# Adding up the softmax exponentials in two operations of 512 elements instead of one of 1024

**Profiler page.** The page is one execution under the profiler, slowest core; times in us unless marked ns, Lnnn a source line. Parts: engine busy times, 40 slices in busy tenths (PEclk is TensorE's granted clock), DMA queues, the critical chain, the costliest instruction groups (busy, mean ns, idle before and its releaser), DMA issues.

```text
span 283.8 us, 3499 instructions
## 1 busy us (share of the span) xinstructions
PE 258.4 (91%) x1136; PEld 156.9 (55%) x1136; DVE 219.0 (77%) x360; ACT 140.7 (50%) x208; POOL 151.9 (54%) x79
## 2 busy tenths in 40 slices
PE   0659969999999999999999999999789999989995
PEld 0647746554454757457665555565345766446851
DVE  3797986978997769856888867987997366895844
ACT  0555255544564755343565556237324685633570
POOL 8296004486669567658636876656676566700000
PEclk9999979999999999999999999999999999999999
DMA  7504010211000131000004010000000000000123
GB/s 267 215 0 109 6 38 18 56 37 40 0 1 3 37 74 40 2 0 1 2 13 98 0 40 0 0 1 3 0 0 2 2 0 0 2 0 0 74 77 148
DMA packets 4625, 9.97 MB, mean 35 GB/s; under 512 B 832, under 2 KB 1024, under 8 KB 4608
## 3 DMA queue, kind: packets, MB, share of 16 engines
q1 hardware_dynamic: 4464, 9.73, 11.6%
q10 hardware_dynamic: 144, 0.01, 0.0%
HBM read 3.42 MB, written 2.10 MB: 19 GB/s over the span
## 4 chain that ended last, share of the span: by engine, by line
PE 68%; DVE 21%; ACT 3%; POOL 3%; issue 2%; DMA 1%; POOLq 1%; ACTq 0%; DVEq 0%
PE ps L959 17%; PE ps L943 9%; PE ps L865 9%; PE ps L944 8%; DVE mx L700 7%; PE ps L813 6%; PE ps L814 6%; PE ps L815 5%; PE ps L876 2%; DVE khl L693 2%; PE ps L920 2%; PE ps L926 2%; POOL esum L469 2%; DMA vec<-vecs 1%; DVE khl L743 1%
## 5 line engine op out<-in xcount | busy, mean ns | idle before, releaser
L469 POOL TENSOR_TENSOR esum<-esum,ex 128x1024 f32<-128x1024 f32 x47 | 113.9, 2423 | 46.5 <-ACT ex L583 44.3
L700 DVE TENSOR_REDUCE mx<-ps 128x1 f32<-128x512 f32 x128 | 82.3, 682 | 26.8 <-PE ps L865 25.8
L583 ACT ACTIVATE ex<-ps 128x1024 f32<-128x1024 f32 x64 | 65.3, 1023 | 64.5 <-PE ps L944 63.9
L959 PE MATMUL ps<-ex,vt 128*64 128x512 f32 x256 | 61.9, 604 | 0.0
L943 PE MATMUL ps<-qhh,khl 128*128 128x512 f32 x128 | 53.3, 416 | 0.0
L944 PE MATMUL ps<-q,k 128*128 128x512 f32 x128 | 50.8, 397 | 0.0
L865 PE MATMUL ps<-khl,qhh 128*128 128x512 f32 (+1 forms) x128 | 46.5, 425 | 3.5 <-DVE mx L700 2.8
L469 POOL TENSOR_TENSOR esum<-ex 128x1024 f32<-128x1024 f32 x8 | 19.2, 2405 | 40.6 <-ACT ex L583 40.6
L865 PEld LDWEIGHTS ps<-khl,qhh 128*128 128x128 f32 (+1 forms) x128 | 22.9, 189 | 24.5 <-DVE mx L700 12.7
L943 PEld LDWEIGHTS ps<-qhh,khl 128*128 128x128 f32 x128 | 24.4, 191 | 17.1 <-issue 10.9
L959 PEld LDWEIGHTS ps<-ex,vt 128*64 128x64 f32 x256 | 15.7, 136 | 29.9 <-issue 24.8
(11 more groups left out here) (125 smaller groups left out, 345.5 us busy)
## 6 DMA issues: line engine op xcount, KB each, us to landing
xs<-x SPq DMA_DIRECT2D x4, 512.0 KB, 5.2
qhh<-qhh SPq DMA_DIRECT2D x16, 128.0 KB, 2.3
k<-khl SPq DMA_DIRECT2D x8, 256.0 KB, 3.4
out<-xs SPq DMA_DIRECT2D x8, 256.0 KB, 2.0
wraw<-w_all SPq DMA_DIRECT2D x1, 640.0 KB, 8.9
wraw<-w_all SPq DMA_DIRECT2D x1, 512.0 KB, 8.0
q<-stage SPq DMA_DIRECT2D x16, 2.0 KB
ww<-ww_all SPq DMA_DIRECT2D x1, 128.0 KB, 8.5
```

Of the source, the lines that this page charges most:

```text
L469: nc.gpsimd.tensor_tensor(e, a, ex[:, g % EXP_BUFS, :], ALU.add).then_inc(summed, 1)
L583: nc.scalar.activation(ex[:, g % EXP_BUFS, :], flat[:, cols(g % 2, 2 * HALF)], ACT.Exp, scale=SCALE).then_inc(exp_done, 1)
L700: nc.vector.tensor_reduce(mx[:, u % 2, j, n:n + 1], w, axis=AX.X, op=ALU.max).then_inc(freed["dve"], 1)
L959: last = nc.tensor.matmul(ps[half(h), ACC, :], vt[:, p // 2, t, c:c + HC], ex[:, g % EXP_BUFS, cols(h)], start=(t == 0), stop=(t == TILES ...
```

**Starting point.**

- time, median of 3 runs (lowest to highest): 285.03 us (284.84 to 285.89)
- profiled execution: own time; span: 285.5 us; 283.8 us
- granted TensorE clock, mean of the span: 0.994
- TensorE matmuls busy: 258.4 us (91%)
- VectorE busy: 219.0 us (77%)
- GpSimd busy: 151.9 us (54%)
- ScalarE busy: 140.7 us (50%)
- chain that ended last, by engine: PE 68%, DVE 21%, ACT 3%, POOL 3%

**Computes.**

```python
q = conv1x1(h_, wq, bq).reshape(b, HEADS, hc, n)      # b 2, HEADS 4, hc 64, n 1024
k = conv1x1(h_, wk, bk).reshape(b, HEADS, hc, n)
v = conv1x1(h_, wv, bv).reshape(b, HEADS, hc, n)
scores = jnp.einsum('bhcn,bhcm->bhnm', q, k) * scale
attn = jax.nn.softmax(scores, axis=-1)
out = jnp.einsum('bhnm,bhcm->bhcn', attn, v)
x = x + conv1x1(out, wo, bo)                           # then _L1_conv_ref(x, ...)
```

**Patch.** Each addition of 128 x 1024 becomes two of 128 x 512, first the columns of one head, then those of the other (`cols(h)` is the slice from 512h to 512h + 512). The waits stand ahead of the first operation as before, the second is issued right behind it without a wait, and it alone raises the semaphore `summed`.

```diff
                     a = ex[:, (g - 1) % EXP_BUFS, :] if t == 1 else e
-                    nc.gpsimd.tensor_tensor(e, a, ex[:, g % EXP_BUFS, :], ALU.add).then_inc(summed, 1)
+                    nc.gpsimd.tensor_tensor(e[:, cols(0)], a[:, cols(0)], ex[:, g % EXP_BUFS, cols(0)], ALU.add)
+                    nc.gpsimd.tensor_tensor(e[:, cols(1)], a[:, cols(1)], ex[:, g % EXP_BUFS, cols(1)],
+                                            ALU.add).then_inc(summed, 1)
```

**Predicted.** TensorE, and VectorE from about 195 to 213 us, were taken to set the pace. 285.0 - 1.2 (stall at 203 us) + 0.4 (fixed costs) + 0.4 (slipping-in at the end) = 284.6 us, range 282.9 to 286.2.

**Effect.** Run time went up by 0.66%.

The kernel with the halves takes 287.49 us (median of 5 runs, 286.65 to 287.68) against 285.63 us (284.84 to 286.02) for five runs of the kernel before, three of which gave the 285.03 us above: a ratio of 1.0066, interval 1.0042 to 1.0090, or 1.9 us slower. The profiled execution took 287.61 us with a span of 285.9 us and a granted clock of 0.982; another run at 0.994, the clock of before, took 287.36 us, so the clock is not what differs.

The account below looks back on a forecast made before the run.

Parts of the forecast that it names:

- The second operation's fixed cost: Each GpSimd addition: the second half adds an estimated 0.1 us, so a pair takes about 2.5 us.
- The end of the loop: Last three additions: 0.3 to 0.4 us later from fixed costs, plus 0.4 from VectorE's split slipping in between halves.
- VectorE's stall at 203 us: Pooling on the chain slips in between two halves of an addition, so its wait falls by 1.2 us.
- the stalls it looked at: VectorE's long stalls near 113 and 140 us lie off the chain, where TensorE sets the pace.
- the slack of GpSimd: Through the loop, GpSimd's additions take 2.42 us each and mostly wait for ScalarE's next exponentials.
- The strongest counter-case: In the loop, VectorE's shorter stalls also release row maxima for TensorE; several 1.2 us return, ending at 282.5 us; faster: 0.23.

Follow-up runs that it names:

- quarters: Each addition made in four pieces of 256 elements, against the kernel before with whole additions: 289.03 us, ratio 1.0116 (1.0096 to 1.0137).

**Why the prediction was wrong: the seam was paid for and gave nothing back.**

The main cause of the 1.9 us (ratio 1.0066): two operations of 512 keep GpSimd busy longer than one of 1024 (2.66 us instead of 2.52 from one addition to the next), and this came due where TensorE or VectorE waits for the additions, while the seam saved VectorE next to nothing. About half of the loss fell at the end of the loop, the other half in the loop, where VectorE waits for GpSimd. With halves in the last three additions alone the kernel lost 0.86 us, with halves in all the others 0.67 us.

The forecast was 284.6 us, no change that counts; the time was 287.49. Of the 2.9 us between them 0.6 is the base, 285.0 us by three runs and 285.63 by five. Nearly all the rest lies in two terms: a gain of 1.2 us at one stall of VectorE that came to a loss of 0.44 in that stretch, and a loss of 0.50 that the sum did not have.

**The second operation's fixed cost: right in kind, nearly half as large again.** The prediction took 0.1 us from memsets. Within a run of additions one start follows the other by 2.66 us instead of 2.52: 0.14 us for each, and 0.41 us for the last three, where 0.3 to 0.4 had been forecast.

**The end of the loop: nearly right, for partly other reasons.** Forecast were 0.8 us, 0.4 of them from VectorE slipping in between the halves; the stretch from the third last addition to the sum over the partitions grew by 0.91 us. With halves there and nowhere else VectorE did get in between twice, and it cost 0.87 us, 0.46 of them for these two turns. In the changed kernel the turns cost only 0.20 us, and 0.29 went into a pause of GpSimd ahead of the last addition (0.43 us instead of 0.14), which was not forecast; that 0.91 came out near 0.8 is in part luck. With VectorE's work moved away, halves still cost 0.72 us over whole additions: 0.41 of fixed cost and 0.31 of that pause.

**The step that failed: VectorE's stall at 203 us, worth 1.2 us.** The prediction counted on a pooling operation of VectorE, on the chain, that had waited for a whole addition and would now wait for half of one. So far it was as forecast: the pooling of 128 x 256 got in behind the first half, and its time fell from 2.52 to 1.40 us on the chain. But the step ended with that operation. The cast right behind it now met the second half and took 1.28 us instead of 0.30. Four other operations of the same stretch of VectorE began beside a second half; the prediction put the gain of such a one at nothing, but it waits to the end of a pair that the fixed cost has made longer, 0.12 to 0.16 us more each. So this stretch lost 0.44 us where 1.2 were to be won. Nearly the whole wait was handed to the next operation: the pooling and the two operations behind it went from 3.31 to 3.16 us. Pieces of 256 did shorten the pooling to 0.84 us, and the three operations together to 2.44 us. Unit 6 as a whole, the seventh of the loop's eight units, in which this stretch lies, gained 0.15 us, with TensorE setting the pace and its granted clock at 0.72 from 200 to 206 us, while the end lost 2.2 us and what follows it 1.9, and the kernel took 289.03 us. What such shorter stalls are worth at the full clock stays open. The Trainium skill (SBUF — State Buffer, Who interferes with whom) says that a VectorE instruction with two SBUF inputs contends with a GpSimd instruction that reads SBUF, that one in a two-port mode contends with GpSimd too, and that whoever issues first has the shared ports for the whole instruction. The trace agrees: the pooling ended 0.27 to 0.29 us behind the piece that was running, be it 1024, 512 or 256 columns wide.

**What the prediction left out: a wait that was not there before.** It said that in the middle of the loop TensorE sets the pace and stalls of VectorE are free. That held for the stalls it looked at. But four additions in a row ended at 167.72 us instead of 166.98, 0.18 us of it the distance at which the traces stood already and the rest fixed costs, and a product on VectorE that had begun just before their end and run free (0.68 us) now waited (1.21 us). TensorE waited for the row maxima behind it, and 0.5 us were lost. The prediction counted the slack of GpSimd as an average over the loop; what mattered was which piece was still running when the product began. With pieces of 256 the run of additions reached farther still, but the product waited for one short piece, took 0.73 us, and nothing was lost there. With whole additions and a memset ahead of each, which made the run 0.1 us longer, it took 0.77 us, and 0.03 were lost there.

The parts are 0.91 at the end, 0.50 at 167 us and 0.48 from there to the end of unit 6, less 0.14 gained in unit 1 (its cause stays open): 1.75 us, against 1.9 measured. The traces before and after show the 0.50 and the 0.48 in the operations named. The run with halves everywhere but at the end showed 0.47 and 0.50 again, and the one with halves and VectorE's work moved out of the end 0.51 and 0.48. That these two fall away when the additions of unit 4 or 6 alone are left whole was not tried. The strongest counter-case had been put on the faster side, at 282.5 us; the time ended above the range on the other side.

**What to carry to other kernels.**

A seam in an instruction that locks a neighbour out can hand most of the wait to what comes next on the neighbour, if that has to wait for the same instruction; look at the two or three operations behind the stalled one before you count the gain. Price the extra instructions where they run back to back, at the end of the chain and in the bursts, and look for operations that just miss the lock now. An engine with 46% of idle time can still be on the path for its last three instructions.

**What the runs showed of the hardware.**

- GpSimd paused for 0.41 to 0.45 us ahead of its last addition in the three kernels that have about 50 GpSimd instructions more than before by then (halves, memsets, halves with VectorE's work moved), where it otherwise takes 0.14 us from one addition to the next. With whole additions and no memset, or halves at the end alone, there was no pause. In the three the instruction queue q14 moved eight packets within the span, and one of them began 1.08 to 1.09 us behind the pause's start; the kernels with whole additions or halves at the end alone have seven and none near. With halves everywhere but at the end the eighth came behind the additions, and nothing paused at the end. With quarters there were eight too, none of them near the additions at the end. The packet began 0.64 to 0.67 us after GpSimd had gone on, so GpSimd did not wait for that packet itself. The kernel with memsets has one more such place: at 87.0 us an addition began 0.29 us behind the end of its memset, where it otherwise begins 0.05 us ahead of it, and a packet followed 0.64 us later. With halves a packet at 87.65 us fell beside a running piece, and no pause shows. That asking for instructions makes the pauses is likely by these distances, and not shown. The Trainium skill (Runtime: NRT & Kernel Launch, Instruction fetch mechanics) holds the cost of crossing from one block of instructions to the next to be mostly hidden; here, if it is that, 0.3 us of it showed.
- A piece of 256, 512 or 1024 fp32 columns takes GpSimd 0.735, 1.285 and 2.39 us (medians): 2.15 us per 1000 columns, and some 0.18 us for each instruction, of which a little overlaps with the next.
- With quarters, after TensorE had stood 2.89 us for the last addition, its granted clock averaged 0.62 from 248.3 to 252.0 us, that is part of the time at 1.2 instead of 2.4 GHz, and four matmuls of 128 x 512 took 1.99 us where they had taken 1.06. After the waits of 0.64 us (before) and 1.56 us (halves) it stayed at 1.00. The same kernel had a granted clock of 0.72 from 200 to 206 us after TensorE had stood 1.75 us; before and with halves it had stood 1.45 and 1.59 us at that place, and the clock stayed at 1.00.
- At the end of a GpSimd piece the VectorE operation that had waited went first, and GpSimd's next piece waited for it: beside the pooling at 203 us the second half took 1.47 us instead of 1.29, and with pieces of 256 the piece behind the product at 166 us took 1.18 us instead of 0.735.
